# A recommendation model in one kernel: chunk 0 gathered as two tables for 64 samples, with its Gram stage in two halves

**Profiler page.** How to read it: one execution, slowest core, us unless ns; L and a number is a source line. 1 busy time by engine, 2 the same in 40 slices (tenths; PEclk the granted TensorE clock), 3 DMA queues, 4 the chain that set the end, 5 groups by cost and what they waited for, 6 DMA issues and landing times.

```text
span 206.7 us, 4346 instructions
## 1 busy us (share of the span) xinstructions
PE 185.6 (90%) x1799; PEld 150.5 (73%) x1799; DVE 85.8 (42%) x147; ACT 58.0 (28%) x102; POOL 114.7 (55%) x115
## 2 busy tenths in 40 slices
PE   7799869687959865999999999999999999999993
PEld 6335347487947644798788879878888978888882
DVE  3524278549841641332336334134534412441332
ACT  2140746412810540231213323121243302120204
POOL 3777787788887788877777777777700000000000
PEclk9757999969996997999999999999999999999999
DMA  1988895696567894145446443543510030000000
GB/s 31 326 176 259 251 323 182 156 277 163 110 167 253 233 348 80 22 57 121 88 54 154 53 51 56 118 89 50 140 32 0 0 77 26 0 0 0 0 3 0
DMA packets 10695, 23.38 MB, mean 113 GB/s; under 512 B 3007, under 2 KB 5090, under 8 KB 10684
## 3 DMA queue, kind: packets, MB, share of 16 engines
q0 software_dynamic: 3808, 8.26, 23.2%
q1 hardware_dynamic: 6876, 14.96, 22.0%
HBM read 20.23 MB, written 2.99 MB: 112 GB/s over the span
## 4 chain that ended last, share of the span: by engine, by line
POOL 42%; PE 41%; issue 12%; DMA 2%; DVE 1%; ACT 0%; POOLq 0%; DVEq 0%
POOL gathered L274 39%; PE sum_ps L696 15%; PE gram_ps L696 9%; PE gram_ps L689 8%; PE turn_ps L724 3%; DMA gathered<-in_L_rec_emb_tables,rows 2%; PE feat_ps L671 2%; PE feat_ps L798 1%; PE sum_ps L707 1%; PE sum_ps L706 1%; PE sum_ps L711 1%; POOL w_raw L248 1%; POOL w_lo L266 1%; POOL w_hi L264 1%; DVE sums L532 0%
## 5 line engine op out<-in xcount | busy, mean ns | idle before, releaser
L274 POOL DMA_INDIRECT gathered<-in_L_rec_emb_tables,rows x104 | 107.0, 1029 | 31.8 <-issue 30.9
L689 PEld LDWEIGHTS gram_ps<-feat 128*27 128x27 f32 x1024 | 31.0, 108 | 4.5 <-issue 3.7
L689 PE MATMUL gram_ps<-feat 128*27 128x27 f32 x1024 | 32.4, 191 | 2.1 <-issue 1.1
L418 ACT ACTIVATE h_hi<-turn_ps 128x512 fp32r<-128x512 f32 (+1 forms) x21 | 12.1, 577 | 70.8 <-PE turn_ps L724 70.8
L696 PE MATMUL sum_ps<-w_hi,h_hi 128*128 128x512 f32 (+1 forms) x72 | 29.6, 412 | 0.4 <-DVE h_lo L520 0.4
L696 PE MATMUL sum_ps<-w_hi,h_lo 128*128 128x512 f32 (+1 forms) x72 | 27.9, 387 | 0.0
L696 PE MATMUL sum_ps<-w_lo,h_hi 128*128 128x512 f32 (+1 forms) x72 | 27.7, 385 | 0.0
L671 PE MATMUL feat_ps<-ident,gathered 128*128 128x128 f32 x104 | 15.8, 282 | 6.2 <-DMA gathered<-in_L_rec_emb_tables,rows 5.4
L671 PEld LDWEIGHTS feat_ps<-ident,gathered 128*128 128x128 f32 x104 | 12.2, 144 | 11.1 <-DMA gathered<-in_L_rec_emb_tables,rows 6.0
L520 DVE SCALAR_TENSOR_TENSOR h_lo<-turn_ps,h_hi 128x512 fp32r<-128x512 f32 (+1 forms) x21 | 14.0, 665 | 13.5 <-ACT h_hi L418 13.5
L486 DVE TENSOR_TENSOR w_lo<-w_raw,w_hi 128x1024 fp32r<-128x1024 f32 (+1 forms) x16 | 19.0, 1218 | 1.3 <-ACT w_hi L385 1.2
(11 more groups left out here) (87 smaller groups left out, 214.4 us busy)
## 6 DMA issues: line engine op xcount, KB each, us to landing
w_raw<-in_L_rec_tw SPq DMA_DIRECT2D x4, 1024.0 KB, 7.8
w_raw<-in_L_rec_tw SPq DMA_DIRECT2D x6, 512.0 KB, 7.1
gathered<-in_L_rec_emb_tables,rows POOLq DMA_INDIRECT x104, 3.7
xpart<-xpart_dram SPq DMA_DIRECT2D x3, 512.0 KB, 4.5
b<-in_L_rec_tb SPq DMA_DIRECT2D x2, 512.0 KB, 7.6
xpart_dram<-share_stage SPq DMA_DIRECT2D x2, 512.0 KB, 5.0
gram_dram<-gram SPq DMA_DIRECT2D x4, 175.5 KB
gram_dram<-gram SPq DMA_DIRECT2D x8, 84.5 KB
```

The costliest lines, as they stand in the source:

```text
L274: pool.indirect_dma_start(out=gat[:, k, :], out_offset=None, in_=all_rows, in_offset=bass.IndirectOffsetOnAxis(ap=rows[:, col:col + 1], ax ...
L418: act.activation(dst, turn_ps[half][:, 0:width].rearrange("p (k b) -> p k b", b=P), ACT.Relu).then_inc(turn_hi[half], 1)
L689: m = pe.matmul(gram_ps[r % 2][0:NF, s * NF:(s + 1) * NF], sample, sample, start=True, stop=True)
```

**Timings so far.**

| | before |
|---|---|
| time, median of 3 runs | 206.61 us (205.75 to 207.52) |
| span of the profiled execution | 206.7 us |
| PE busy | 185.6 us (90%) |
| POOL busy | 114.7 us (55%) |
| DVE busy | 85.8 us (42%) |
| ACT busy | 58.0 us (28%) |
| chain that ended last | POOL 42%, PE 41%, issue 12%, DMA 2% |

**Computes.**

```
x = dense                                  # 512 x 13
for w, b in bottom: x = relu(x @ w + b)    # 13 -> 512 -> 256 -> 128
feats = tables[t][indices[t]]              # 26 x 512 x 128
T = concat([x[None], feats])               # per sample 27 x 128
Z = einsum('bie,bje->bij', T, T)           # Gram table, 27 x 27 per sample
x = concat([x, Z[:, upper triangle]])      # 128 + 351 = 479
for w, b in top: x = relu(x @ w + b)       # 479 -> 1024 -> 1024 -> 512 -> 256 -> 1, the last a sigmoid
```

**Patch.** For chunk 0 alone the indices are turned so that gather k brings tables of one pair for 64 samples: partitions 0 to 63 hold the even table, 64 to 127 the odd one. Gathers 0 to 12 bring all tables for samples 0 to 63, gathers 13 to 25 for samples 64 to 127. The one turn of the indices becomes four small matmuls. The groups of chunk 0 have other sizes. The Gram stage of chunk 0 runs as two halves of four rounds, the first ahead of the shares. The first two loads of w3 are issued behind the bottom layers and ahead of the store of share 1, and no longer behind groups 5 and 7. The order of weight cuts on ACT and DVE changes with it.

```diff
+HEAD = (4, 3, 4, 2, 4, 4, 3, 2)
@@ gpsimd
-                for g, size in enumerate(GROUPS):
-                    if c > 0:
+                first, sizes = (HEAD_FIRST, HEAD) if c == 0 else (FIRST, GROUPS)
+                for g, size in enumerate(sizes):
+                    if c == 1:
+                        last = FIRST[g] + size - 1
+                        pool.wait_ge(turned, sum(start <= last for start in HEAD_FIRST))
+                    elif c > 1:
                         pool.wait_ge(turned, NG * (c - 1) + g + 1)
@@ sync
             load_w2(3)
-            behind(5)
-            store_share(1, sums)
-            behind(7)
             sp.wait_ge(bot_full, 7)
             sp.wait_ge(x_hi, 1)
             sp.wait_ge(x_raw, 1)
             load_w3(0)
             load_w3(1)
+            store_share(1, sums)
@@ scalar
+            def head_features(g):
+                act.wait_ge(turned, g + 1)
+                n, h = 2 * HEAD[g], g // (NG // 2)
+                f = 1 + 2 * (HEAD_FIRST[g] - h * n_tab // 2)
+                act.activation(feat[:, h * SUB:(h + 1) * SUB, f:f + n],
+                               feat_ps[0][:, 0:n * SUB].rearrange("p (f b) -> p b f", f=n),
+                               ACT.Copy).then_inc(feat_even, 1)
...
-            features(0, 0)
+            head_features(0)
             act.wait_ge(x_raw, 1)
             act.activation(feat[:, :, 0], xT[:, 0:P], ACT.Copy).then_inc(feat_x, 1)
+            head_features(2)
             cut(W2 + 3)
+            gram_out(0, (0, 2))
             cut(W2 + 4)
-            features(0, 2)
             cut(W2 + 5)
-            features(0, 4)
+            head_features(4)
             cut(W2 + 6)
             cut(W2 + 7)
-            features(0, 6)
-            gram_out(0)
+            head_features(6)
+            gram_out(0, (4, 6))
@@ vector
-            features(0, 1)
+            head_features(1)
+            head_features(3)
+            gram_out(0, (), (1, 3))
             dve.wait_ge(b0_in, DMA)
...
             share(0, xpart)
             share(1, sums)
-            features(0, 3)
+            head_features(5)
             share(2, stage2)
-            features(0, 5)
             share(3, stage3)
             cut(W2 + 2)
-            features(0, 7)
+            head_features(7)
             cut(W2 + 3)
-            gram_out(0, (W2 + 4, W2 + 5, W2 + 6))
-            for i in range(W2 + 7, W3 + 2):
+            gram_out(0, (W2 + 4, W2 + 5), (5, 7))
+            for i in range(W2 + 6, W3 + 2):
                 cut(i)
             pairs(0)
@@ tensor
+            def head_gram(h):
+                pe.wait_ge(feat_x, 1)
+                pe.wait_ge(feat_even, NG // 4 * (h + 1))
+                pe.wait_ge(feat_odd, NG // 4 * (h + 1))
+                gram_rounds(0, range(h * ZR // 2, (h + 1) * ZR // 2))
...
-            pe.transpose(turn_ps[0][:, 0:n_tab], by_chunk[:, 0, :], ident[0:n_tab, 0:n_tab]).then_inc(early_turned, 1)
+            for h in range(2):
+                for odd in range(2):
+                    t = pe.matmul(turn_ps[0][odd * SUB:(odd + 1) * SUB, h * n_tab // 2:(h + 1) * n_tab // 2],
+                                  by_chunk[:, 0, h * SUB:(h + 1) * SUB], ident[0:n_tab, odd:n_tab:2],
+                                  start=True, stop=True)
+            t.then_inc(early_turned, 1)
...
-            features(0, 0)
-            features(0, 1)
+            for g in range(NG // 2):
+                features(0, g)
+            head_gram(0)
...
+                if c == 1:
+                    pe.wait_ge(gram_even, ZR // 2)
+                    pe.wait_ge(gram_odd, ZR // 2)
...
             share(0)
-            features(0, 2)
             share(1)
-            features(0, 3)
-            share(2)
             features(0, 4)
             features(0, 5)
+            share(2)
             share(3)
             keep_warm(10, turn_ps[0])
             features(0, 6)
             features(0, 7)
             for half in range(2):
                 pe.wait_ge(sum_read[half], 2)
-            gram(0)
+            head_gram(1)
             keep_warm(62, turn_ps[0])
```

More of the change, by code:

```diff
@@ L64, in dlrm_program @@
     FIRST = [sum(GROUPS[:g]) for g in range(NG)]
+    HEAD_FIRST = [sum(HEAD[:g]) for g in range(NG)]
+    SUB = P // 2
     ZS = 16
@@ L267, in _ @@
                                        ALU.subtract).then_inc(w4_lo, 1)
-                for g, size in enumerate(GROUPS):
-                    if c > 0:
+                first, sizes = (HEAD_FIRST, HEAD) if c == 0 else (FIRST, GROUPS)
[4 more added lines that the diff above has]
+                    elif c > 1:
                         pool.wait_ge(turned, NG * (c - 1) + g + 1)
-                    for k in range(FIRST[g], FIRST[g] + size):
+                    for k in range(first[g], first[g] + size):
                         col = c * n_tab + k
@@ L297, in behind @@
             def behind(g):
-                sp.wait_ge(loaded[g], DMA * GROUPS[g])
+                sp.wait_ge(loaded[g], DMA * HEAD[g])
             def load_w2(i):
@@ L398, in features, with gram_out @@
                                ACT.Copy).then_inc(feat_even, 1)
-            def gram_out(c):
+            def gram_out(c, rounds=range(0, ZR, 2)):
                 act.wait_ge(gram_stored, 3 * DMA * c)
-                for r in range(0, ZR, 2):
+                for r in rounds:
                     act.wait_ge(gram_done, ZR * c + r + 1)
@@ L486, in cut, with head_features @@
                 dve.tensor_tensor(piece[i][1], piece[i][2], piece[i][0].bitcast(F32), ALU.subtract).then_inc(w_lo, 1)
+            def head_features(g):
+                dve.wait_ge(turned, g + 1)
+                n, h = 2 * HEAD[g], g // (NG // 2)
+                f = 1 + 2 * (HEAD_FIRST[g] - h * n_tab // 2)
+                dve.tensor_copy(feat[:, h * SUB:(h + 1) * SUB, f:f + n],
+                                feat_ps[1][:, 0:n * SUB].rearrange("p (f b) -> p b f", f=n)).then_inc(feat_odd, 1)
             def features(c, g):
@@ L493, in features, with gram_out @@
                                 feat_ps[1][:, 0:n * P].rearrange("p (f b) -> p b f", f=n)).then_inc(feat_odd, 1)
-            def gram_out(c, cuts=()):
+            def gram_out(c, cuts=(), rounds=range(1, ZR, 2)):
                 dve.wait_ge(gram_stored, 3 * DMA * c)
-                for r in range(1, ZR, 2):
+                for at, r in enumerate(rounds):
                     dve.wait_ge(gram_done, ZR * c + r + 1)
@@ L503, in gram_out @@
                                     table[:, JA:NF, :]).then_inc(gram_odd, 1)
-                    for i in cuts[r // 2:r // 2 + 1]:
+                    for i in cuts[at:at + 1]:
                         cut(i)
@@ L662, in features @@
             def features(c, g):
-                n = GROUPS[g]
-                pe.wait_ge(loaded[g], DMA * n * (c + 1))
+                n = HEAD[g] if isinstance(c, int) else GROUPS[g]
+                start = HEAD_FIRST[g] if isinstance(c, int) else FIRST[g]
+                pe.wait_ge(loaded[g], DMA * (HEAD[g] + GROUPS[g] * c))
                 if g % 2 == 0:
@@ L670, in features @@
                 for k in range(n):
-                    t = pe.transpose(feat_ps[g % 2][:, k * P:(k + 1) * P], gat[:, FIRST[g] + k, :], ident[:, :])
+                    t = pe.transpose(feat_ps[g % 2][:, k * P:(k + 1) * P], gat[:, start + k, :], ident[:, :])
                 t.then_inc(turned, 1)
@@ L679, in gram, with gram_rounds @@
                 pe.wait_ge(feat_odd, NG // 2 * (c + 1))
-                for r in range(ZR):
+                gram_rounds(c, range(ZR))
+            def head_gram(h):
[3 more added lines that the diff above has]
+                gram_rounds(0, range(h * ZR // 2, (h + 1) * ZR // 2))
+            def gram_rounds(c, rounds):
+                for r in rounds:
                     if r % 2 == 0:
```

**Forecast.** The prediction took POOL's gather stream to bound the kernel. Earlier PE work counted 0, the later first gather +0.3 and the weight cuts -0.1: +0.2 on 206.61, put at 206.7 us, range 205.2 to 208.2.

**Effect.** Change in run time: +0.61%.

| | before | after |
|---|---|---|
| time, median of 20 runs each | 207.58 us (205.75 to 209.0) | 208.47 us (206.84 to 210.08) |
| ratio | | 1.0061 (95% interval 1.0038 to 1.0083) |
| span of the profiled execution | 206.7 us | 206.1 us |
| PE, POOL busy | 185.6, 114.7 us | 184.3, 112.8 us |

The changed kernel is slower by 0.6%, about 1 us. The profiled executions say the opposite, 206.1 against 206.7 us. In every execution listed with both, the time is about 2 us longer than the span, so the 20 times of before stand for spans of roughly 204 to 207 us and its profiled one is near their upper end. One trace against one trace is not the comparison here. What each trace shows well is the mechanism.

What follows compares the result with a forecast made beforehand.

Steps and rivals of the forecast that it cites:

- What sets the end: Whole kernel: POOL's gather stream, one gather every 1.25 us until chunk 2's last at 116.14 us, bounds it; PE only follows.
- The later first gather: Ahead of POOL's first gather: the index turn, 0.32 us on PE, becomes four small products, adding 0.3 us.
- The subtractions: Gathers meeting DVE weight cuts around the Gram copies: two and six cuts cost about 4.5 instead of 4.6 us, -0.1.
- The base of the sum: Time of the kernel before, 206.61 us, to which the forecast added its terms.
- Worth at the end: 0: PE in chunk 0: pair features about 2 us earlier, swallowed by an equally longer gather wait in chunk 1; gain 0.
- its rival: Longer chunk 1 wait keeps PE's clock down longer and cuts hit two more gathers: about 209 us; slower by over 1%, chance 0.16.

**Why the prediction missed.**

**What sets the end.** The prediction said that POOL's gathers pace the kernel, that PE only follows, and that PE work finished earlier in chunk 0 is swallowed by its wait for gathers in chunk 1, so is worth nothing at the end. As to the gain this held: PE began the first layer 1.57 us earlier (estimated: about 2), and its waits for gathers in chunk 1 grew from 3.2 to 4.7 us. Behind chunk 1 it held in most traces and not in all. The table has three traces of the kernel before and six of the changed kernel and its variants, all in us. "Gram stage 1" and "2" are those of chunks 1 and 2, and filler is matmuls whose results nobody reads, put into PE's waits in chunk 1.

| trace | last gather of chunk 2 | from there to Gram stage 2 | Gram stage 1 took | span |
|---|---|---|---|---|
| before, first | 116.14 | 4.54 | 7.78 | 206.7 |
| before, second | 116.42 | 4.77 | 8.95 | 207.2 |
| before, third | 113.94 | 4.53 | 7.79 | 204.3 |
| changed | 114.93 | 5.09 | 8.95 | 206.1 |
| changed, PE's first pass written out | 114.89 | 4.57 | 7.76 | 205.4 |
| the same with filler | 115.26 | 4.53 | 7.76 | 206.8 |
| changed, one index turn | 115.05 | 4.76 | 7.79 | 205.9 |
| changed, w3 loads put back | 115.92 | 5.59 | 9.09 | 207.6 |
| layout alone | 115.40 | 4.57 | 7.78 | 206.1 |

From Gram stage 2 to the end all but one take 85.8 to 86.1 us; with filler it was 87.0, with a stop of 0.55 us inside that stage. So the place of POOL's last gather of chunk 2, and how far PE stands behind it, give the span. Where PE still waits for that gather the distance is 4.5 to 4.8 us. In the three traces with Gram stage 1 at 8.95 or 9.09 us PE no longer waits for it, and the distance is 4.77, 5.09 and 5.59 us. With the subtractions on DVE replaced by zero writes, so that gathers are not held up, the changed kernel took 202.04 us and the one before 202.81: there the change does no harm.

**The later first gather, forecast +0.3 us.** It is +0.35 us in the traces (5.54 against 5.19). With the old single index turn, which puts the first gather back at 5.19 us and mixes up the features of chunk 0 at the same amount of work, the changed kernel took 208.03 us against 208.23 to 208.47 for the others with four products and no filler; that fits, within a spread of 1 us and more.

**The subtractions, forecast 4.5 instead of 4.6 us.** This is the time that gathers lose by meeting DVE's weight subtractions. The term was mis-sized for this trace pair, and the step was of the wrong kind. From 38 to 60 us the gathers lost 6.0 us in the first trace of before and 4.9 in that of after (sums of what each row has above its usual length); the prediction had left out the two meetings at 38.9 and 41.9 of before (0.42 and 1.01 us). But up to the last gather of chunk 2 the loss was 8.3, 8.7 and 6.3 us in three traces of the same kernel before. A sum laid on one trace carried that chance, 2.4 us wide, as if it were the kernel's.

**The base of the sum.** It started from 206.61 us, the median of three runs; over 20 runs the kernel before took 207.58, and these 0.97 us are half of the miss from 206.7 to 208.47. The terms +0.3 and -0.1 on 206.61 make 206.8, and the forecast was put at 206.7.

**The step that failed: "Worth at the end: 0", in a sum with no term for the clock.** The prediction named a longer wait in chunk 1 with a clock that stays down as its rival only, together with badly fallen subtractions. In the changed kernel's trace the half clock (1.2 GHz) reached into Gram stage 1, which took 8.95 instead of 7.78 us. From the end of that stage to the start of Gram stage 2 PE took 28.0 us in the first trace of before, where it waits once more for a gather, and 27.4 us in the changed one, where it waits for none. So PE had 0.6 us in hand there: of the 1.17 us that the clock cost, 0.6 were hidden and 0.55 came through (5.09 against 4.54 us behind the last gather). With the w3 loads put back it was 1.05 us in the traced execution (5.59 against 4.54). Early PE work bought nothing, and what the clock did behind the wait could cost.

That the longer waits bring this about is not shown. All nine traces of the table have a stretch at the half clock somewhere between 70 and 91 us; what differs is where it falls. It fell into Gram stage 1 with 3.7 us of waits for gathers in chunk 1 in the second trace of before, and ahead of it with 4.7 us of waits in the changed kernel with PE's first pass written out. Of the changed kernel's 20 executions, 11 had a mean granted clock of 0.943 or less and took 209.18 us on average, the other nine 207.82. Of the 85 later executions of the kernel before, 5 were so low. The mean over an execution does not tell which stage was slow: the changed kernel's traced one, with Gram stage 1 at 8.95 us, had 0.959.

**The main cause of the measured outcome.** That PE's earlier work brings no gain is shown: the gather stream on POOL sets the pace up to chunk 1, and PE's waits for it grew by 1.5 us. The loss of about 1 us is real. Five kernels with the Gram stage in halves, 68 executions, average 208.39 us, the kernel before in 105 executions 207.33 (one execution of 598 us left out), and each of the five by itself is on average 0.9 to 1.2 us above the kernel before that ran beside it. It comes mostly with the new order of the Gram halves, features, copies and subtractions, not with the w3 loads (put back: 208.38 us) nor with the later start (taken away: 208.03 us, still 0.96 above before). The new layout of the gathers alone, with the old order, is 0.34 us above before by the averages, which fits the 0.35 us of the later start but is within the noise (median 208.00 us, ratio 1.0008, 0.9970 to 1.0046).

What in the new order costs the rest is open. The half clock in Gram stage 1 is seen to cost 0.55 and 1.05 us in single executions. That it is all of the rest is not shown: with PE's waits in chunk 1 filled, the kernel stayed at 208.42 us, and the same kernel without filler had no execution with a mean clock under 0.949 and still took 208.23.

**What to carry to other kernels.**

Where one engine's stream paces the kernel, work moved forward on another buys only a longer wait. It can still cost: ask how much time the waiting engine has in hand behind that wait (0.6 us here), and what a stretch at the half clock would take of it. Before a sum is laid on one trace, look where its execution stands among the times, and take a second trace: the time that gathers lost to subtractions on another engine differed by 2.4 us between three executions of this kernel without any edit. An effect of half a per cent wants the kernel run against itself as a control.

**What the runs showed of the hardware that was not expected.**

The subtraction of two SBUF tiles on DVE holds up a gather that POOL issues, by up to 1.03 us each (1.97 against 0.94 us), while a write of the same 128 x 1024 tile on DVE holds up none (0.94 us throughout). With the subtractions replaced by such writes, which are also shorter, the last gather of chunk 2 moved from 116.14 to 108.96 us, and the kernel from 207.63 to 202.81 us: more than the whole change was about. And the same 256 matmuls of the same program, the Gram stage of chunk 1, took 7.78 us in one execution and 8.95 in another, with a mean granted clock of 1.00 and 0.83 from 84 to 94 us.
